# All turns of a four-phase kernel written out, its routing packed into fewer turns, and one VectorE block cut in three

## The chip, the cores and the metric

The kernel runs on one core of a Trainium2 chip. The metric is device time of the whole kernel in microseconds (us), one launch. The core has a matrix engine (TensorE, PE in the rows; its weight loads are told apart as PEld), a vector engine (VectorE, DVE), a scalar engine (ScalarE, ACT), GpSimd (POOL) and a sync engine that issues transfers (SyncE, SP). Each engine runs its own program, and the programs meet only at semaphores.

## The reference

The input is x, 8 sequences of 512 tokens with 128 features, in float32. Four steps follow one another, and each adds to x where the reference says so:

```
qkv = x @ w_qkv.T + b_qkv                      # phase 1: 16 heads of 8 features
x   = softmax(q k.T / sqrt(8) + alibi_causal_mask) v @ w_out.T + b_out
x   = shared FFN (squared relu) + routed experts, weighted by trunc(prob)   # the routed part is skipped when all weights are 0
qkv = x @ w_in.T                               # phase 3: Chebyshev attention, 11 orders, no softmax
kv  = sum over tokens of T_m(k) v ;  out = sum over d, m of beta_m T_m(q) kv
x   = ... light local attention: 4 windows of 128 tokens, 8 heads of 64, softmax
s   = x . routing_token ; 50 steps of coordinate descent ; top-k 256 (keys) and 128 (queries) of 512
x   = ... heavy attention of the 128 chosen queries to the 256 chosen keys, scattered back   # phase 4
```

The coordinate descent is a chain: each step needs the log-sum-exp of the step before. For 8 sequences there are 16 routings, and all 16 go through it together.

## The kernel before

Four functions with the same frame, `layer0`, `gates`/`routed_experts`, `layer1` and `heavy`, run one after another. In `layer0`, `layer1` and `heavy` a batch (one sequence) is worked on over several turns: in turn i the kernel does the attention of batch i, beside the projections ("front") of batch i+1, beside the norms of batch i+2. So there are turns -2 to 7. `pipelined` (L229) runs them on each engine: turns -2 and -1 are straight code, turns 0 to 5 are a hardware loop of three passes with two turns in its body (L237), turns 6 and 7 are straight again. In a looped turn the batch number is in a register, so the thresholds of semaphore waits are worked out in registers and the waits compare against them.

What an engine does in a turn, and in which order, is a plan: a list of named steps that all engines walk through, each taking the steps that concern it. For `layer0` the plan comes from a table of due times (`L0_AT`, `l0_plan`). For `layer1` it comes from `l1_plan` (L877). That function takes the five steps of each of the 4 local-attention windows (`GAPS`: scores, turned_scores, weigh, turn_out, project_out), and spreads the pieces of the next batch's front between them in the order of `FRONT`, by their `COST`. `BESIDE` puts the Chebyshev products of keys and queries behind certain steps, and `over` spreads the routing's slots over the steps of the turn.

The steps of `layer1` that matter below:

- `sum_keys` (L1116, TensorE): the sum over tokens of Chebyshev keys times values, in 4 parts that add up in one PSUM bank. When the fourth is done, VectorE copies the bank out and combines the 11 orders in 16 operations (L1382 to L1399), the last of them a transpose whose output the products `cheb_out` read. The bank is free for its next user when the transpose is done.
- `cheb_out` (L1131, TensorE): the Chebyshev outputs, into banks 4 to 7. The routing uses columns of bank 7, so the first of them waits in every turn for the routing's last step of that turn: `if i < B - 2: pe.wait_ge(r_made, i + 3)`.
- `local_q`, `local_k`, `local_v`: projections of the next batch's local attention, four each.
- `scores` (L1148, TensorE), then the row maximum (L1410) and its subtraction (L1412) on VectorE, `turned_scores` (L1155), the exponential on ScalarE, `weigh` (L1164), then on VectorE the reciprocal (L1420) and the normalisation (L1422), then `turn_out` (L1170, TensorE) turns the window's output, ScalarE copies it (L1274), and `project_out` (L1176).
- `cut`, `sum`, `rebase`: one step of the descent is a cut on VectorE (L1461: a minimum with a running sum) and a sum on TensorE (L1186: a 128x1 product that adds over partitions). After 7 of them (`INNER`) six small VectorE operations (L1464 to L1471) and an exponential on ScalarE (L1281) make a new base, the rebase. There are 7 rebases; before the change turns -1 to 5 have one each, with 7 cuts and 7 sums.
- `score`, `pick`, `place`: the final scores, then 32 picks on VectorE, each of which finds the 8 largest of a row (L1483) and replaces them (L1484), and the places of the chosen. Picks 0 to 13 stand in turn 6, 14 to 31 in turn 7.

## Time and profile before

| | us |
|---|---|
| median of 3 timed runs | 1257.0 (1254.84 to 1260.45) |
| profiled execution | 1244.2 |
| its span | 1242.5 |
| mean granted TensorE clock in it | 0.909 |
| first phase (`layer0`) | from 24 to 536 |
| gates, routed experts | 536 to 544 |
| third phase (`layer1`): setting up / turns -2 to 7 | 544 to 574 / 574 to 1071 |
| fourth phase (`heavy`) | 1071 to 1242 |

The times of the phases are those of the profiled execution, counted from the span's start. In the tables by stretch further down each row begins with a stretch from:to, which is a turn; then its length, the busy time and number of instructions of TensorE, of its weight loads, VectorE, ScalarE and GpSimd, the granted clock of TensorE (1.00 is full speed), the DMA engines' busy share and the GB/s that they moved. A row of a timeline is: start, duration, engine, line, operation, output<-inputs, shape, count, and in square brackets how long the engine stood idle before it and who released it; "issue" means that no engine is seen to have released it.

### The profile page before, as it was taken

Reading aid. Unit: us, or ns where it says so; the run is one execution under the profiler, and the core shown is the slowest. Engines: PE = TensorE matmul, PEld = TensorE weight load, DVE = VectorE, ACT = ScalarE, POOL = GpSimd, SP = SyncE. Lnnn points to the kernel's source line nnn. Section 1 sums busy time; section 2 is a strip of 40 time slices with the busy share of each in tenths; the row PEclk is TensorE's granted clock in tenths of the full one; section 3 lists DMA queues with packets and bytes.
Section 4 is the critical chain, followed back from the end, with each engine's and each line's share of the span. In section 5 each row is a group of like instructions: output and inputs, shape, how many; then the busy total and the mean of one; then the engine's idle time right before and its main releaser. Section 6 shows DMA issues by size and latency. Waiting matters only on the chain. (4 is left out here: it accounts for less than half of the span.)

```text
span 1242.5 us, 23097 instructions
## 1 busy us (share of the span) xinstructions
PE 1023.4 (82%) x7827; PEld 667.0 (54%) x7882; DVE 772.8 (62%) x2109; ACT 472.0 (38%) x829; POOL 44.5 (4%) x56
## 2 busy tenths in 40 slices
PE   1478897989798999829889898979898777699997
PEld 1224544444444455423556575656566456488886
DVE  6487775777577757167474656646564967565553
ACT  0115563647364745706234342415243211122321
POOL 4100000000000000010000000000000000000000
PEclk8579999999899999959899999989899885799998
DMA  7322303031212210000000000000000000000000
GB/s 178 81 53 42 67 15 70 27 55 40 45 38 45 54 28 3 1 1 3 1 2 1 1 3 1 1 3 2 1 1 4 1 1 1 1 10 17 8 17 17
DMA packets 34943, 29.13 MB, mean 23 GB/s; under 512 B 5248, under 2 KB 33632, under 8 KB 34816
## 3 DMA queue, kind: packets, MB, share of 16 engines
q1 hardware_dynamic: 30400, 23.84, 8.5%
q10 hardware_dynamic: 4416, 3.67, 1.1%
q8 instruction: 70, 1.15, 0.4%
q14 instruction: 57, 0.47, 0.1%
HBM read 18.10 MB, written 8.45 MB: 21 GB/s over the span
## 5 line engine op out<-in xcount | busy, mean ns | idle before, releaser
L654 DVE TENSOR_REDUCE l_mx<-ps 128x1 f32<-128x512 f32 (+3 forms) x352 | 214.3, 639 | 81.9 <-PE ps L492 77.6
L585 ACT ACTIVATE l_PT<-ps 128x512 f32<-128x512 f32 x320 | 181.2, 596 | 94.3 <-PE ps L512 90.8
L488 PE MATMUL ps<-l_kS,l_qS 128*128 128x256 bf16 (+3 forms) x489 | 124.4, 311 | 21.8 <-DVE l_mx L654 12.4
L508 PE MATMUL ps<-l_qS,l_kS 128*128 128x128 bf16 (+3 forms) x480 | 110.9, 300 | 0.4 <-ACT l_PT L585 0.2
L488 PEld LDWEIGHTS ps<-l_kS,l_qS 128*128 128x128 bf16 x512 | 44.4, 99 | 107.6 <-DVE l_mx L654 62.7
L492 PE MATMUL ps<-maskb,identb 128*128 128x128 bf16 (+2 forms) x352 | 88.9, 253 | 7.6 <-DVE l_mx L654 6.6
L512 PE MATMUL ps<-maskb,identb 128*128 128x256 bf16 (+1 forms) x320 | 81.7, 255 | 10.6 <-issue 5.7
L526 PE MATMUL ps<-l_PT,l_va 128*32 128x512 f32 (+3 forms) x1024 | 88.7, 442 | 1.7 <-ACT l_PT L585 1.7
L1164 PEld LDWEIGHTS ps<-l_lv,l_PT 128*128 128x128 f32 x512 | 65.2, 204 | 21.0 <-issue 14.5
L1164 PE MATMUL ps<-l_lv,l_PT 128*128 128x65 f32 x512 | 66.7, 287 | 6.8 <-issue 3.5
L508 PEld LDWEIGHTS ps<-l_qS,l_kS 128*128 128x128 bf16 x512 | 45.0, 100 | 48.8 <-issue 13.5
L1270 ACT ACTIVATE l_PT<-ps 128x1024 f32<-128x1024 f32 x32 | 32.7, 1022 | 96.0 <-PE ps L1155 96.0
L1410 DVE TENSOR_REDUCE l_mx<-ps 128x8 f32<-128x1024 f32 x32 | 39.2, 1225 | 32.3 <-PE ps L1148 28.8
L1274 ACT COPY l_oT<-ps 128x512 f32<-128x512 f32 x32 | 18.7, 583 | 100.9 <-PE ps L1170 100.9
L1369 DVE COPY l_lv<-ps 128x512 f32<-128x512 f32 x32 | 21.8, 681 | 51.6 <-PE ps L1106 49.7
L1148 PEld LDWEIGHTS ps<-l_lk,l_lq 64*128 64x128 f32 x512 | 36.2, 214 | 26.1 <-ACT l_oT L1274 13.5
L1148 PE MATMUL ps<-l_lk,l_lq 64*128 64x128 f32 x512 | 43.0, 315 | 6.0 <-issue 3.9
L1131 PE MATMUL ps<-l_tq,l_kvd 32*32 32x512 f32 x704 | 33.8, 753 | 15.1 <-DVE l_low L1471 14.2
L1170 PE MATMUL ps<-ident,l_o 128*128 128x128 f32 x128 | 22.9, 307 | 26.8 <-DVE l_o L1422 25.4
L1106 PE MATMUL ps<-wkvl,l_xlT 128*128 128x512 f32 x64 | 38.1, 679 | 6.2 <-ACT l_ob L1248 6.2
L1155 PEld LDWEIGHTS ps<-ident,l_below 128*128 128x128 f32 x256 | 29.7, 147 | 24.9 <-DVE l_below L1412 13.1
L1155 PE MATMUL ps<-ident,l_below 128*128 128x128 f32 x256 | 36.8, 290 | 7.1 <-DVE l_below L1412 6.7
(285 smaller groups left out, 1875.7 us busy)
## 6 DMA issues: line engine op xcount, KB each, us to landing
by_feature<-l_part SPq DMA_DIRECT2D x16, 384.0 KB, 2.5
l_qS<-by_feature SPq DMA_DIRECT2D x96, 64.0 KB
l_kS<-by_feature SPq DMA_DIRECT2D x96, 64.0 KB
out_dram<-xs SPq DMA_DIRECT2D x8, 256.0 KB, 2.3
w<-in_L_ffn_W_dram ACTq DMA_DIRECT2D x2, 256.0 KB, 11.4
nat<-in_L_ffn_wkv_heavy_dram SPq DMA_DIRECT2D x1, 512.0 KB, 10.4
xs<-in_L_attn_x_dram SPq DMA_DIRECT2D x1, 512.0 KB, 12.6
wkvl<-in_L_ffn_wkv_light_dram ACTq DMA_DIRECT2D x1, 512.0 KB, 7.7
```

The costliest lines, as they stand in the source:

```text
L488: pe.matmul(ps[:, n % 2, x * N:(x + 1) * N], lhsT=q[:, h, qt * P:(qt + 1) * P], rhs=k[:, h, 0:N], start=x == 0, stop=False)
L492: pe.matmul(diagonals, lhsT=g.identb[:], rhs=g.maskb[:, 0:1, :].to_broadcast([P, X, P]), start=False, stop=True).then_inc(scored, 1)
L508: pe.matmul(ps[:, bank, c:c + N], lhsT=kS[a][:, h, kt * P:(kt + 1) * P], rhs=qS[a][:, h, kt * P:S], start=c == 0, stop=False)
L512: pe.matmul(diagonals, lhsT=g.identb[:], rhs=g.maskb[:, 1:2, :].to_broadcast([P, len(blocks), P]), start=False, stop=True).then_inc(st_mad ...
L526: ins = pe.matmul(ps[32 * hh:32 * hh + 32, BANK_O + grp % 2, kt * P:S], lhsT=va[a][:, kt, 4 * grp + hh, :], rhs=PT[:, u % PT_SLOTS, c:c + ...
L585: act.activation(PT[:, n % PT_SLOTS, :], ps[:, BANK_S + n % SLOTS, :], ACT.Exp).then_inc(exped, 1)
L654: dve.tensor_reduce(mx[:, grp % 2, qt, heads[0]:heads[-1] + 1], ps[:, n % 2, 0:len(heads) * (qt + 1) * P].rearrange("p (h k) -> p h k", h= ...
L1106: ins = pe.matmul(full, lhsT=xlT[:, tok], rhs=g.wkvl[:, 512:1024], start=True, stop=True)
L1148: ins = pe.matmul(ps[:, par, c * P:(c + 1) * P], lhsT=lq[a][rows, c, tok], rhs=lk[a][rows, c, tok], start=True, stop=True)
L1155: ins = pe.transpose(ps[:, par, c * P:(c + 1) * P], below[:, par, c, :], g.ident[:])
L1164: ins = pe.matmul(ps[:, 2 + par, c * (HDL + 1):(c + 1) * (HDL + 1)], lhsT=PT[:, par, c * P:(c + 1) * P], rhs=lv[a][:, n, h, :], start=True ...
L1410: link(dve.tensor_reduce(mx[:], scores, AX.X, ALU.max))
```

## The change

There are four parts.

1. `pipelined` writes out all ten turns. The loop, its register and the parameter `j` go, every wait has a constant, and a plan is given the number of its turn.
2. `routing_slots` no longer gives each turn the same slots. The 56 slots of cuts, sums and rebases go 5 to turn -1, 11 each to turns 0 to 3 and 7 to turn 4. The score is in turn 5, and the picks are 10, 12 and 10 in turns 5, 6 and 7.
3. In `FRONT` the four `sum_keys` stand ahead of `local_k` 2 and 3. The combination is a piece of its own, `kv`, in three parts of 4, 3 and 9 operations, with one key projection between each. A new semaphore, `kv_copied`, frees the bank after the copy. The products of `BESIDE` stand one place earlier.
4. `cheb_out` waits for the reader of the last sum that stands ahead of it in the whole program: the rebase if it was a group's last, the next cut otherwise.

```
-    turn(-2, plan(False, False, True), 0)
-    turn(-1, plan(False, True, True), 1)
-    with eng.Fori(0, (B - 2) // 2) as j:
-        turn(j * 2, plan(True, True, True), 0, j)
-        turn(j * 2 + 1, plan(True, True, True), 1, j)
-    turn(B - 2, plan(True, True, False), 0)
-    turn(B - 1, plan(True, False, False), 1)
+    for i in range(-2, B):
+        turn(i, plan(i >= 0, -1 <= i < B - 1, i < B - 2, i), i % 2)
...
-EARLY_PICKS = 14
...
+FILL_SLOTS = 5
+TURN_SLOTS = 11
+PICKED = {B - 3: 10, B - 2: 12, B - 1: PICKS - 22}
+
+
+def routing_slots(i):
+
+    cuts = []
+    for k in range(OUTER):
+        cuts.append([f"cut {k * INNER}"])
+        for n in range(k * INNER, (k + 1) * INNER):
+            cuts.append([f"sum {n}", f"cut {n + 1}" if n % INNER < INNER - 1 else f"rebase {k}"])
+    done = FILL_SLOTS + TURN_SLOTS * i
+    if i == -1:
+        slots = [["fetch 0"]] + [[]] * 6 + [["spread 0"], [], [], ["spread 1"], [], ["start 0"], []] + cuts[:FILL_SLOTS]
+    elif i < B - 3:
+        slots = cuts[done:done + TURN_SLOTS]
...
+        first = sum(count for turn, count in PICKED.items() if turn < i)
+        slots = [[f"pick {n}"] for n in range(first, first + PICKED[i])]
+        if i == B - 3:
+            slots = [["score 0"], [], [], []] + slots
...
 FRONT = ([("turn_xn", 0), ("turn_xr", 0), ("cheb_k", 0), ("cheb_q", 0), ("cheb_v", 0)]
-         + [(name, c) for name in ("local_q", "local_k") for c in range(4)]
-         + [("sum_keys", t) for t in range(T)] + [("local_v", c) for c in range(3)] + [("cheb_out", n) for n in range(3)] + [("local_v", 3)]
+         + [("local_q", c) for c in range(4)] + [("local_k", 0), ("local_k", 1)] + [("sum_keys", t) for t in range(T)]
+         + [("kv", 0), ("local_k", 2), ("kv", 1), ("local_k", 3), ("kv", 2)] + [("local_v", c) for c in range(3)] + [("cheb_out", n) for n in range(3)] + [("local_v", 3)]
...
-COST = {"sum_keys": 0.75, "cheb_project": 0.5}
+COST = {"sum_keys": 0.75, "cheb_project": 0.5, "kv": 0}
...
-                            if i < B - 2:
-                                pe.wait_ge(r_made, i + 3)
+                            sums = summing.get("last", 0)
+                            if sums % INNER == INNER - 1:
+                                pe.wait_ge(r_made, sums // INNER + 2)
+                            else:
+                                pe.wait_ge(parted, sums + 2)
...
+                        if n == 0:
+                            dve.wait_ge(kv_prod, upto(b, T, T))
+                            dve.wait_ge(kvT_made, upto(b, 1, 0))
+                            sums = ps[:, bank_of["sum_keys", 0], 0:11 * 32].rearrange("p (n d) -> p n d", n=11)
+                            dve.tensor_copy(kvT[:], sums).then_inc(kv_copied, 1)
...
```

How the programs of the engines change is shown at three places; the numbers behind a name are line numbers of each kernel, which differ by a few. First TensorE in the first phase, at the end of a looped turn with an odd number, before: the shared FFN's last products (L544, L545), the row maxima's turning (L497), and the next turn's first scores (L508, L512).

```order
L545 MATMUL ps<-ws,l_h 128x128
L544 MATMUL ps<-wt,l_oT 128x128
L545 MATMUL ps<-ws,l_h 128x128
L495 REGISTER_ALU
L497 MATMUL ps<-identb,l_mpart 12x128 x4
L237 REGISTER_ALU
L237 COMPARE_AND_BRANCH
L508 MATMUL ps<-l_qS,l_kS 128x512
L512 MATMUL ps<-maskb,identb 128x128
```

And the same place after:

```order
L540 MATMUL ps<-ws,l_h 128x128
L539 MATMUL ps<-wt,l_oT 128x128
L540 MATMUL ps<-ws,l_h 128x128
L492 MATMUL ps<-identb,l_mpart 12x128 x4
L503 MATMUL ps<-l_qS,l_kS 128x512
L507 MATMUL ps<-maskb,identb 128x128
L503 MATMUL ps<-l_qS,l_kS 128x512
```

The branch and the register operations are gone between the two turns; the products stand in the same order.

Second TensorE in the third phase, at the key sums of a turn with windows, before: key sums L1116, key projections L1104, value projections L1106, the routing's sum L1186, scores L1148, turned scores L1155, projection of a window's output L1176.

```order
L1104 MATMUL ps<-l_xlT,wkvl 128x512
L1148 MATMUL ps<-l_lk,l_lq 128x128 x8
L1176 MATMUL ps<-wol,l_oT 128x128 x4
L1113 ISA
L1116 MATMUL ps<-l_tk,l_vc 32x352 x4
L1185 REGISTER_ALU
L1186 MATMUL ps<-l_part,l_kblk 128x1
L1116 MATMUL ps<-l_tk,l_vc 32x352 x8
L1155 MATMUL ps<-ident,l_below 128x128 x8
L1116 MATMUL ps<-l_tk,l_vc 32x352 x4
L1106 MATMUL ps<-wkvl,l_xlT 128x512
```

After (key sums L1112, key projections L1100, value projections L1102, turning of a window's output L1169, scores L1147, turned scores L1154, L1175, weighing L1163):

```order
L1112 MATMUL ps<-l_tk,l_vc 32x352 x4
L1169 MATMUL ps<-ident,l_o 128x128 x4
L1112 MATMUL ps<-l_tk,l_vc 32x352 x4
L1186 MATMUL ps<-l_part,l_kblk 128x1
L1147 MATMUL ps<-l_lk,l_lq 128x128 x8
L1175 MATMUL ps<-wol,l_oT 128x128 x4
L1112 MATMUL ps<-l_tk,l_vc 32x352 x4
L1186 MATMUL ps<-l_part,l_kblk 128x1
L1112 MATMUL ps<-l_tk,l_vc 32x352 x4
L1100 MATMUL ps<-l_xlT,wkvl 128x512
L1154 MATMUL ps<-ident,l_below 128x128 x8
L1100 MATMUL ps<-l_xlT,wkvl 128x512
```

The key sums now begin ahead of the turning of a window's output and two key projections follow them, where a value projection followed directly; of the routing's sums two stand among them, where one stood.

Third VectorE in the third phase's turn 6, ahead of the normalisation of a window's output, before: picks L1483 and L1484, Chebyshev products of keys L1356 and of queries L1364, normalisation L1420 and L1422.

```order
L1483 MAX l_top<-l_work 16x8
L1484 MATCH_REPLACE l_work<-l_top,l_work 16x512
L1364 SCALAR_TENSOR_TENSOR l_tq<-l_tq 128x512
L1483 MAX l_top<-l_work 16x8
L1484 MATCH_REPLACE l_work<-l_top,l_work 16x512
L1356 SCALAR_TENSOR_TENSOR l_tk<-l_tk 128x512
L1364 SCALAR_TENSOR_TENSOR l_tq<-l_tq 128x512
L1483 MAX l_top<-l_work 16x8
L1484 MATCH_REPLACE l_work<-l_top,l_work 16x512
L1420 RECIPROCAL l_rsum<-ps 128x8
L1422 TENSOR_TENSOR l_o<-ps,l_rsum 128x4x64 x2
```

After (picks L1484 and L1485, products L1353 and L1361, normalisation L1421 and L1423), in the same stretch of turn 6:

```order
L1353 SCALAR_TENSOR_TENSOR l_tk<-l_tk 128x512
L1484 MAX l_top<-l_work 16x8
L1485 MATCH_REPLACE l_work<-l_top,l_work 16x512
L1361 SCALAR_TENSOR_TENSOR l_tq<-l_tq 128x512
L1353 SCALAR_TENSOR_TENSOR l_tk<-l_tk 128x512 x2
L1484 MAX l_top<-l_work 16x8
L1485 MATCH_REPLACE l_work<-l_top,l_work 16x512
L1361 SCALAR_TENSOR_TENSOR l_tq<-l_tq 128x512
L1421 RECIPROCAL l_rsum<-ps 128x8
L1423 TENSOR_TENSOR l_o<-ps,l_rsum 128x4x64 x2
```

In the stretch shown, two picks stand ahead of the normalisation where three stood, and five of the Chebyshev products where three stood.

## Rows read from the trace of the kernel before

**Rows 1.** Busy time of each engine over the span, from the page

```profile
PE 1023.4 (82%) x7827; PEld 667.0 (54%) x7882; DVE 772.8 (62%) x2109; ACT 472.0 (38%) x829; POOL 44.5 (4%) x56
```

**Rows 2.** Table by stretch: first phase turns 1, 2, 5, 6; third phase -1, 1 to 7

```profile
153.30:210.30 57.00, 51.33 (x411) 28.31 (x418) 40.48 (x117) 31.86 (x57) 2.91 (x3) 0.97 0.19 45
210.30:271.00 60.70, 51.74 (x411) 28.32 (x418) 41.11 (x118) 31.85 (x57) 2.90 (x3) 0.94 0.19 39
389.90:445.60 55.70, 50.09 (x411) 27.18 (x418) 40.48 (x117) 31.84 (x57) 2.92 (x3) 1.00 0.21 47
445.60:497.30 51.70, 48.73 (x403) 27.22 (x410) 33.47 (x86) 28.44 (x50) 1.03 (x1) 0.97 0.01 3
574.00:613.00 39.00, 32.54 (x236) 17.57 (x235) 21.50 (x70) 14.27 (x30) 0.00 (x0) 0.87 0.01 2
666.90:721.30 54.40, 47.83 (x420) 33.68 (x416) 33.19 (x87) 20.34 (x34) 0.00 (x0) 1.00 0.01 2
721.30:778.90 57.60, 50.12 (x432) 35.97 (x434) 33.19 (x87) 20.39 (x34) 0.00 (x0) 0.97 0.01 2
778.90:836.00 57.10, 50.46 (x420) 34.64 (x416) 33.19 (x87) 20.34 (x34) 0.00 (x0) 0.94 0.01 2
836.00:895.30 59.30, 51.87 (x432) 36.02 (x434) 33.19 (x87) 20.29 (x34) 0.00 (x0) 0.94 0.01 2
895.30:949.70 54.40, 48.28 (x428) 34.21 (x426) 33.18 (x87) 20.34 (x34) 0.00 (x0) 1.00 0.01 1
949.70:1012.70 63.00, 51.78 (x422) 35.73 (x418) 48.16 (x102) 20.05 (x33) 0.00 (x0) 0.89 0.01 2
1012.70:1071.00 58.30, 37.64 (x200) 32.35 (x200) 43.64 (x87) 6.43 (x8) 0.00 (x0) 0.62 0.00 1
```

**Rows 3.** Line 237, TensorE's branches: first, third and fourth phase (ns min/median/max)

```profile
L237 PEldq COMPARE_BRANCH  x3: 83/3435/3525, 210.5 to 445.8; - x3
...
L237 PEldq COMPARE_BRANCH  x3: 79/3331/3852, 719.0 to 947.4; - x3
...
L237 PEldq COMPARE_BRANCH  x3: 76/222/231, 1123.7 to 1200.4; - x3
```

**Rows 4.** Timeline, TensorE behind the first phase's first return (idle before it in brackets)

```profile
214.76 0.31 PE L512 MATMUL ps<-maskb,identb 128*128 128x128 bf16 x1 [4.00 <-issue]
```

**Rows 5.** Timeline, turn -1 of the third phase: the combination and what follows

```profile
590.43 0.52 DVE L1382 COPY l_kvT<-ps 128x352 f32<-128x352 f32 x1 [1.06 <-PE ps L1116]
...
593.93 0.55 DVE L1399 STREAM_TRANSPOSE l_kvd<-l_kvT 128x352 f32<-128x352 f32 x1
...
594.71 0.58 PE L1186 MATMUL ps<-l_part,l_kblk 128*128 128x1 f32 x2 [3.07 <-DVE l_low L1461]
```

**Rows 6.** Timeline, turn 1 of the third phase: two waits of TensorE

```profile
701.47 0.66 PE L1170 MATMUL ps<-ident,l_o 128*128 128x128 f32 x4 [1.94 <-DVE l_o L1422]
...
705.38 1.22 DVE L1412 TENSOR_TENSOR l_below<-ps,l_mx 128x1024 f32<-128x1024 f32 x1
...
707.34 0.25 DVE L1471 TENSOR_SCALAR l_low<-l_s,l_col 128x64 f32<-128x64 f32 x1
...
707.85 0.72 PE L1131 MATMUL ps<-l_tq,l_kvd 32*32 32x512 f32 x16 [2.46 <-DVE l_low L1471]
```

**Rows 7.** Line 1186, the routing's sums

```profile
L1186 PE MATMUL ps<-l_part,l_kblk x98: 167/250/371, 585.5 to 932.5; 128*128 128x1 f32 x98
```

**Rows 8.** Lines 1483 and 1484, the two operations of a pick

```profile
L1483 DVE MAX8 l_top<-l_work x31: 671/672/683, 966.4 to 1061.2; 8x8 f32<-8x512 f32 x16, 16x8 f32<-16x512 f32 x15
...
L1484 DVE MATCH_REPLACE8 l_work<-l_top,l_work x31: 662/664/665, 967.2 to 1062.0; 8x512 f32<-8x512 f32 x16, 16x512 f32<-16x512 f32 x15
```

**Rows 9.** Timeline, turn 6 of the third phase: TensorE turns a window's output

```profile
973.77 1.12 PE L1170 MATMUL ps<-ident,l_o 128*128 128x128 f32 x4 [3.99 <-DVE l_o L1422]
...
992.50 1.12 PE L1170 MATMUL ps<-ident,l_o 128*128 128x128 f32 x4 [5.01 <-DVE l_o L1422]
```

**Rows 10.** Timeline, turn 7 of the third phase: VectorE before the last window's normalisation

```profile
1037.50 0.21 DVE L1420 RECIPROCAL l_rsum<-ps 128x8 f32<-128x8 f32 x1 [2.35 <-issue]
```

More of the change, by code:

```diff
@@ L836 @@
 PICKS = KEEP[0] // 8
-EARLY_PICKS = 14
-def routing_slots(front, second):
-    if front:
-        slots = [] if second else [["fetch 0"]] + [[]] * 6 + [["spread 0"], [], [], ["spread 1"], [], ["start 0"], []]
-        slots.append(["cut 0"])
-        for k in range(INNER):
-            slots.append([f"sum {k}", f"cut {k + 1}" if k < INNER - 1 else "rebase 0"])
-    elif second:
-        slots = [["score 0"], [], [], []] + [[f"pick {n}"] for n in range(EARLY_PICKS)]
-    else:
-        slots = [[f"pick {n}"] for n in range(EARLY_PICKS, PICKS)] + [["place 0"], ["place 1"]]
+FILL_SLOTS = 5
[12 more added lines that the diff above has]
+        slots = cuts[done:done + TURN_SLOTS]
+    else:
+        first = sum(count for turn, count in PICKED.items() if turn < i)
+        slots = [[f"pick {n}"] for n in range(first, first + PICKED[i])]
+        if i == B - 3:
+            slots = [["score 0"], [], [], []] + slots
+        elif i == B - 1:
+            slots += [["place 0"], ["place 1"]]
     return [[(name, int(n)) for name, n in (step.split() for step in slot)] for slot in slots]
@@ L1060, in _, with turn @@
             pe.wait_ge(ones_set, 5)
-            def turn(i, plan, a, j=None):
+            summing = {}
+            def turn(i, plan, a):
                 nxt = 1 - a
                 last = {}
-                for name, n in FRONT if j is not None or i >= 0 else ():
+                for name, n in (piece for piece in FRONT if piece[0] != "kv") if i >= 0 else ():
                     if name == "cheb_out":
```

145 lines of the change are left out of this document (66 added, 79 removed).

## The prediction, on record before the run

> **What bounds the kernel now.** I read the busy table first. TensorE is busy for 82% of the span and VectorE for 62% [rows 1]: TensorE is the bound, and time is won where its idle time goes or where it leaves its low clock. The totals say nothing on where that is, so the next view is the table by stretch, one row for each of the turns that tell most [rows 2]. Each row is a turn's length, then the busy time of TensorE, its weight loads, VectorE, ScalarE and GpSimd, each with its count, and the granted clock. The reader is to see three things there. The two halves of the same loop body take different times: in the first phase 57.0 us in turn 1 and 60.7 in turn 2, in the third 54.4 and 57.6, the longer one right behind the loop's return. VectorE has 21 us to spare in the third phase's looped turns (33.2 of 54.4 busy), and 15 in turns 6 and 7, which hold all the picks (48.2 and 43.6 busy). And turns 6, 7 and -1 have the lowest clock, 0.89, 0.62 and 0.87. Then I went to the loop's own line [rows 3], and last to the timelines at places where TensorE waits inside a turn [rows 4 to 10].
>
> The profiled execution took 1244.2 us, 12.8 under the median of the timed runs, 1257.0. Nothing in the profile explains that distance; I make the sum against the profile and carry its difference over to the median.
>
> **Loop returns go.** TensorE's branch at the loop's end occurs three times in each phase: one falls through in 0.08 us, the two that are taken last 3.4 and 3.5 us in the first phase, 3.3 and 3.9 in the third, and 0.22 and 0.23 in the fourth, whose body is shorter [rows 3]. Behind the first of them TensorE idles for 4.00 us, for which no engine is named [rows 4]. By the table, turn 2 less turn 1 is 60.7 - 57.0 = 3.7 us in the first phase and 57.6 - 54.4 = 3.2 in the third [rows 2]. Two returns each: -7.4 and -6.4 (bounds -3.7, if the next turn makes up half, and -8, the whole idle twice; -3.2 and -7.8 for the third). The fourth phase's two are 0.45 together: -0.5. Written out, a turn's last instruction is followed by the next turn's first with nothing between.
>
> The Trainium skill's page "Advanced Engine Details and Errata", section Control Flow Timing, gives about 108 ns for a compare-and-branch. By it the four long returns would be worth an estimated 0.4 us together, not 13.8. The rows disagree, and they decide.
>
> **Register waits go.** In looped turns every semaphore threshold is computed in a register first; none is left after. Only one comparison prices that: the first phase's turn 6, straight, takes 51.7 us with 48.73 of TensorE work, turn 5, looped, 55.7 with 50.09 [rows 2]. Of the 4.0 us, 1.4 are work that turn 6 lacks, so up to 2.6 a turn could be registers; but turn 6 also has 7 us less VectorE work and hardly a DMA. Bounds 0 and -16 for six turns; I take -0.7 a turn, -4, since TensorE's wait for VectorE or ScalarE hides most of what its sequencer does ahead of it. In the third phase I take nothing beyond the returns, and the low-clock time that follows a stall: turns 3 and 4 are 57.1 - 54.4 = 2.7 and 59.3 - 54.4 - 3.2 = 1.7 us above turn 1, at a granted clock of 0.94 against 1.00 [rows 2]. Half of that goes: -2.2 (0 to -4.4).
>
> **Key sums ahead, combination in three.** Today a VectorE block of 16 operations, from the copy out of the bank at 590.43 to the end of the transpose at 594.48, stands as one piece [rows 5]. Behind it queue a cut of the routing and, in turns with windows, the normalisation of window 1's output. TensorE's next sum waits 3.07 us for the cut in turn -1 [rows 5], and the turning of that output waits 1.94 us in turn 1 [rows 6]. Moved ahead of two key projections and cut into 4, 3 and 9 operations, the block lets VectorE's other work in between, and it ends before the value projections begin. For the 1.94 us I take 1.7 in five of the six looped turns: -8.5 (0, if the wait comes back elsewhere, to -9.7). In turn -1 the 3.07 us goes with some of the time at the low clock: -4 (0 to -6).
>
> **The wait at the Chebyshev outputs.** In each looped turn TensorE's first output product waits for the turn's rebase, since they share a bank: 2.46 us in turn 1, the rebase's six small operations queued on VectorE behind a 1.22 us subtraction and ended at 707.59 [rows 6]. After, it waits only for whoever reads the last sum placed ahead of it. With 11 slots a turn this is a rebase again in turns 0 and 4, so nothing there; a cut in turns 1 and 2, which stands behind the same subtraction and saves some 0.8 of the rebase's 1.0 (707.59 less the subtraction's end): -1.6; in turn 3 the rebase is a slot earlier: -2.4. Sum -4.0 (0 to -7.4, as if the wait went in three turns).
>
> **Routing packed into fewer turns.** All 49 sums and their cuts exist before and after; turns 0 to 4 get 10 more between them (7 each before; 10, 9, 10, 9, 7 after), at 0.25 us of TensorE each [rows 7] and a little waiting: 0.3 each, +3 (0 to +10, at 1 us each). VectorE's part, a cut for each, fits in its free 21 us.
>
> **Picks over three turns.** A pick is MAX8 and MATCH_REPLACE8, 0.67 and 0.66 us, with a short load between: about 1.42 us [rows 8]. 14 stand in turn 6 and 18 in turn 7; after, 10, 12 and 10 in turns 5, 6 and 7.
> Turn 5 gains 10 x 1.42 = 14 us of VectorE and the score, and loses some 3.5 of routing: 33.2 becomes 44 of 54 us [rows 2]. What waits then is what waits in turn 6 today, the turning of a window's output, 3.99 and 5.01 us [rows 9], because picks stand ahead of that window's normalisation. In turn 5 I estimate 1.5 and 3.8 us for the same, against which its output wait (2.4) and some low-clock time go: +1.5 (-2 to +10).
> Turn 6 loses two picks (2.8 us), the score, and the block ahead of window 1's normalisation; it takes 63.0 us with 51.78 of TensorE at 0.89 [rows 2], so 11 us could go. I take -7 (0 to -12).
> Turn 7 hides its picks: VectorE idles 2.35 us before the last window's normalisation [rows 10], so 8 fewer of them save only the first one's delay: -1.5 (0 to -6).
>
> **Sum.** -7.4 - 6.4 - 0.5 - 4 - 2.2 - 8.5 - 4 - 4.0 + 3 + 1.5 - 7 - 1.5 = -41.0: 1203.2 for a profiled execution, and 1257.0 - 41.0 = 1216 for the median. The likeliest case's own range, with the terms' bounds partly cancelling, is 1198 to 1232.
>
> **Rivals.**
> A. Register operations are on TensorE's path in every looped turn, so the first phase's turns run at turn 6's pace: -16 in place of -4, 1204. For it: turn 6 idles for 3.0 us, turn 5 for 5.6 [rows 2]. Against: turn 6 has less to wait for.
> B. Waits change places: cuts, sums and combination queue on the same VectorE, so the -8.5 and -4.0 come back as waits at sums, and turn 5 pays for its picks as turn 6 does (63.0 - 54.4 = 8.6 for 14 picks and the score, so about +6 for 10, 4.5 over my term). With turn 6 at -5 that is 1216 + 12.5 + 4.5 + 2 = 1235; with it at 0, 1240. For it: turn 6 shows picks turning into TensorE waits. Against: VectorE's free 21 us in turns 0 to 4.
> C. Slower. The written-out programs of the first and third phase are more than twice as long, and TensorE stops for its instructions as it does at a taken branch, 3.5 us a time. At one stop in each of the 12 turns that were looped, 12 x 3.5 = 42 us eats the whole gain; from there it is slower, and two stops a turn give 1216 + 84 = 1300. Against: turn 6 of the first phase is straight code today and has 3.0 us of idle in all [rows 2].
> The Trainium skill's "Runtime: NRT & Kernel Launch", section Instruction fetch mechanics, says that fetch runs ahead in sequence and is hidden, while a taken branch to a target outside the loaded window stalls: that speaks against C. The long returns of the long bodies beside 0.23 us for the short one agree with it [rows 3].
> D. The idle at a return is not the branch's: something is late at a turn's boundary in any case (the row maxima's way through DRAM, say). Then the -13.8 stays out: 1230. Against: turn 1 has the same boundary ahead of it without a return and is 3.7 us shorter.
>
> **How the numbers follow.** The forecast 0.60; A 0.13; B 0.18; C 0.04; D 0.05. A measurement of this kernel can't tell less than about 0.5% (6.3 us) from no change. The forecast, A and D are faster; of B I count 0.12 faster and 0.06 within 0.5%, for a case in which turn 5 costs its bound of +10 as well. So faster 0.90, same 0.06, slower 0.04. The range runs from 1194, below A and near the forecast's lower bounds, to 1242, above B: outside lie C, the worst of B and the best of A.
>
> **What would show it.** No branch rows on TensorE, and turns 2 and 4 of the first and third phase as long as turns 1 and 3; TensorE's wait at the turning of window 1's output under 0.5 us in turns 0 to 4; a wait at the first Chebyshev output left in turns 0 and 4 only; turn 5 at about 56 us, turn 6 at 56, turn 7 at 57. Long idle of TensorE without a releaser inside straight turns would show C; waits that now end in cuts and sums, at a smaller gain, would show B; first-phase turns of 53 us would show A.

## The result, and the profile after

The changed kernel took 1209.85 us, median of 4 runs (1205.85 to 1217.38), against 1255.92 of the kernel before beside it: ratio 0.9649, 95% interval 0.9601 to 0.9697. In a second series, 6 runs, it was 1207.71 and 0.961 (0.9569 to 0.9652). The forecast was 1216, a ratio of 1216 / 1257.0 = 0.967, so about 41 us of gain where some 46 came. The profiled execution took 1213.47 us with a span of 1211.7 at a granted clock of 0.909; that is only 30.7 less than the profile before, and part of this section is about why.

The page's first row after (busy time, share of the span, count), to be laid beside [rows 1]:

```profile
PE 1028.5 (85%) x7882; PEld 673.5 (56%) x7882; DVE 771.2 (64%) x2109; ACT 472.3 (39%) x829; POOL 44.6 (4%) x56
```

TensorE does the same work in a shorter span; its share rises from 82 to 85%. (The first profile before has 7827 matmul records and this one 7882; the 55 that are missing all belong to the first phase.) The table by stretch, of the turns that [rows 2] shows and in the same order (first phase turns 1, 2, 5, 6; third phase turns -1, 1 to 7; columns: stretch, length, busy time of TensorE, its weight loads, VectorE, ScalarE, GpSimd, then granted clock, DMA share, GB/s):

```profile
158.90:216.80 57.90, 51.98 (x418) 28.53 (x418) 40.98 (x119) 31.90 (x57) 2.91 (x3) 0.97 0.22 42
216.80:274.80 58.00, 51.99 (x418) 28.56 (x418) 40.88 (x119) 31.90 (x57) 2.91 (x3) 0.97 0.22 45
384.50:440.20 55.70, 52.34 (x418) 28.17 (x418) 40.81 (x118) 31.95 (x57) 2.91 (x3) 0.97 0.20 46
440.20:492.00 51.80, 49.28 (x410) 27.24 (x410) 33.59 (x87) 28.58 (x50) 1.03 (x1) 0.96 0.01 2
568.00:599.70 31.70, 27.40 (x230) 15.39 (x229) 19.73 (x60) 14.00 (x28) 0.00 (x0) 1.00 0.01 3
652.10:704.80 52.70, 48.81 (x431) 34.73 (x430) 33.70 (x93) 20.09 (x34) 0.00 (x0) 1.00 0.00 1
704.80:758.50 53.70, 50.25 (x431) 35.12 (x430) 33.80 (x93) 20.12 (x34) 0.00 (x0) 0.97 0.01 1
758.50:809.70 51.20, 48.73 (x430) 34.66 (x428) 34.36 (x98) 20.35 (x35) 0.00 (x0) 1.00 0.00 1
809.70:863.50 53.80, 49.43 (x427) 35.13 (x426) 32.90 (x85) 20.30 (x34) 0.00 (x0) 0.97 0.01 2
863.50:918.10 54.60, 48.40 (x413) 33.74 (x412) 43.54 (x97) 19.95 (x33) 0.00 (x0) 0.97 0.01 2
918.10:974.10 56.00, 49.87 (x413) 34.74 (x412) 44.58 (x94) 20.11 (x33) 0.00 (x0) 0.94 0.00 1
974.10:1035.70 61.60, 42.56 (x217) 36.72 (x216) 33.87 (x67) 6.44 (x8) 0.00 (x0) 0.55 0.00 1
```

In the first phase turns 1 and 2 are now equally long (57.9 and 58.0 against 57.0 and 60.7), while turns 5 and 6 have not moved (55.7 and 51.8 against 55.7 and 51.7). In the third, turn -1 is down from 39.0 to 31.7 at full clock, turns 1 to 4 from 54.4, 57.6, 57.1, 59.3 to 52.7, 53.7, 51.2, 53.8, turn 5 stands, turn 6 is down from 63.0 to 56.0 (from 61.8, counted as in the table below), and turn 7 has not gained. The third phase's turns are cut here at their first scores, and in [rows 2] up to 1.8 us away from there; over turns 1 to 4 the sum before is 228.4 either way.

At the boundary between turns 1 and 2 of the first phase, where [rows 4] has 4.00 us of idle, TensorE's timeline now runs on (start, duration, engine, line, operation, shape, count, idle before it and its releaser):

```profile
216.90 0.39 PE L492 MATMUL ps<-identb,l_mpart 128*12 128x128 bf16 x4 [0.78 <-DVE xs L670]
...
217.22 0.39 PE L503 MATMUL ps<-l_qS,l_kS 128*128 128x512 bf16 x1
```

The first scores of turn 2 follow the row maxima's turning without any idle. The next rows need one thing set right: the plan counts a turn's windows from 0 to 3, and the turning that [rows 6] shows, which the prediction and the expectations call window 1's, is the third of its turn, so window 2's. In the third phase, TensorE's timeline of turn 1 (first two rows), turn 3 and turn 4, to be laid beside [rows 6]:

```profile
686.25 0.66 PE L1169 MATMUL ps<-ident,l_o 128*128 128x128 f32 x4 [0.34 <-DVE l_o L1423]
...
691.84 0.72 PE L1130 MATMUL ps<-l_tq,l_kvd 32*32 32x512 f32 x16 [1.67 <-DVE l_low L1462]
...
796.77 2.35 PE L1130 MATMUL ps<-l_tq,l_kvd 32*32 32x512 f32 x64
...
848.95 3.21 PE L1130 MATMUL ps<-l_tq,l_kvd 32*32 32x512 f32 x64 [2.46 <-DVE l_low L1472]
```

The turning of window 2's output waits 0.34 us where it waited 1.94. The first Chebyshev output waits 1.67 in turn 1, for a cut (L1462) instead of the rebase; in turn 3 it does not wait; in turn 4 it still waits 2.46 us for the rebase (L1472), and in turn 0 2.61. In turn -1 the wait of 3.07 us of [rows 5] has become the longest of several, 1.07:

```profile
586.60 0.38 PE L1186 MATMUL ps<-l_part,l_kblk 128*128 128x1 f32 x2 [1.07 <-DVE l_low L1462]
```

The turning of a window's output in turn 5 (two rows) and turn 6 (two rows), answering to [rows 9]:

```profile
885.66 0.66 PE L1169 MATMUL ps<-ident,l_o 128*128 128x128 f32 x4 [1.70 <-DVE l_o L1423]
...
899.96 0.66 PE L1169 MATMUL ps<-ident,l_o 128*128 128x128 f32 x4 [2.72 <-DVE l_o L1423]
...
941.17 0.66 PE L1169 MATMUL ps<-ident,l_o 128*128 128x128 f32 x4 [1.82 <-DVE l_o L1423]
...
955.88 1.07 PE L1169 MATMUL ps<-ident,l_o 128*128 128x128 f32 x4 [1.98 <-DVE l_o L1423]
```

Turn 5 now has two such waits, 1.70 and 2.72 us; turn 6 has 1.82 and 1.98 where it had 3.99 and 5.01. And in turn 7 VectorE idles 4.7 to 5.3 us before each window's normalisation, where it idled 3.70, 2.35, 1.08 and 0.03 us before the four of them; the 2.35 of [rows 10] belongs to the second, not to the last. One of them after:

```profile
1013.01 0.21 DVE L1421 RECIPROCAL l_rsum<-ps 128x8 f32<-128x8 f32 x1 [5.34 <-issue]
```

Eight picks less there are eight picks' worth of more idle, not a shorter turn.

The sum over the whole, from one instruction to the same one in the two kernels, for the first pair of profiles and for a second pair taken later:

| from - to | forecast | first pair | second pair |
|---|---|---|---|
| start to the end of turn -1 of the first phase | 0 | 97.3 to 98.9: +1.6 | 97.6 to 99.5: +1.9 |
| first phase, turns 0 to 6 | -11.4 | 400.2 to 393.4: -6.8 | 402.1 to 390.3: -11.8 |
| from there to turn 0 of the third phase | -4 | 113.0 to 105.1: -7.9 | 114.5 to 105.2: -9.3 |
| third phase, turns 0 to 6 | -23.6 | 400.4 to 376.6: -23.8 | 400.3 to 373.0: -27.3 |
| turn 7, to the first scores of the fourth phase | -1.5 | 75.5 to 77.9: +2.4 | 77.7 to 75.0: -2.7 |
| from there to the end | -0.5 | 156.0 to 159.8: +3.8 | 160.7 to 159.8: -0.9 |
| sum | -41.0 | -30.7 | -50.1 |

The forecast of the third phase's turns, the sum of seven terms, agrees with both pairs to 4 us. The pairs differ from one another where the granted clock does: the first profile before happened to have a short tail (below).

The third row of that table is mostly turn -1. Here it is by itself, from the turning of its inputs to turn 0's first scores: before, in a kernel with the changed routing but the old order of the key sums, in one with the changed order but the old routing (both among the experiments below), and in the changed kernel (turn -1 is straight code in all four):

```profile
573.00:610.60 37.60, 31.36 (x221) 16.56 (x221) 19.69 (x68) 14.13 (x28) 0.00 (x0) 0.86 0.01 2
```

```profile
564.60:598.50 33.90, 30.38 (x215) 15.59 (x215) 18.09 (x58) 13.66 (x27) 0.00 (x0) 0.85 0.01 3
```

```profile
563.40:596.50 33.10, 29.19 (x219) 15.46 (x219) 19.78 (x73) 14.10 (x28) 0.00 (x0) 0.95 0.01 3
```

```profile
567.00:597.50 30.50, 26.26 (x215) 14.44 (x215) 18.00 (x58) 13.87 (x27) 0.00 (x0) 1.00 0.01 3
```

Turn -1 is 7.1 us shorter, and both parts of the change share in it: the routing alone (4 sums in this turn in place of 7) takes 3.7 us off, the order alone 4.5. Of the 7.1 only 2.0 are idle time; the rest is busy time, of three sums that are gone and of a granted clock of 1.00 in place of 0.86.

### The profile page after: what moved, and what is told of

It reads as the page before. It is cut to its first block and busy times, and to the rows that moved or that the text cites. A ratio compares the mean times of both kernels' runs of the same rounds, so it can differ in the third digit from the quotient of the medians.

```text
span 1211.7 us, 20892 instructions
## 1 busy us (share of the span) xinstructions
PE 1028.5 (85%) x7882; PEld 673.5 (56%) x7882; DVE 771.2 (64%) x2109; ACT 472.3 (39%) x829; POOL 44.6 (4%) x56
## 5 line engine op out<-in xcount | busy, mean ns | idle before, releaser
L483 PE MATMUL ps<-l_kS,l_qS 128*128 128x256 bf16 (+3 forms) x512 | 133.7, 316 | 26.6 <-DVE l_mx L646 12.8
L503 PE MATMUL ps<-l_qS,l_kS 128*128 128x384 bf16 (+3 forms) x512 | 122.1, 306 | 0.1
L1163 PEld LDWEIGHTS ps<-l_lv,l_PT 128*128 128x128 f32 x512 | 67.4, 209 | 21.6 <-issue 13.7
L1163 PE MATMUL ps<-l_lv,l_PT 128*128 128x65 f32 x512 | 68.6, 292 | 6.5 <-ACT l_PT L1270 3.3
L503 PEld LDWEIGHTS ps<-l_qS,l_kS 128*128 128x128 bf16 x512 | 45.1, 100 | 41.1 <-ACT l_PT L580 11.4
L1147 PEld LDWEIGHTS ps<-l_lk,l_lq 64*128 64x128 f32 x512 | 35.5, 211 | 18.3 <-ACT l_oT L1274 15.0
L521 PEld LDWEIGHTS ps<-l_PT,l_va 128*32 128x32 f32 x1024 | 23.4, 108 | 38.3 <-issue 28.2
L1154 PEld LDWEIGHTS ps<-ident,l_below 128*128 128x128 f32 x256 | 31.5, 153 | 23.6 <-DVE l_below L1413 13.2
L1147 PE MATMUL ps<-l_lk,l_lq 64*128 64x128 f32 x512 | 42.1, 310 | 2.7 <-ACT l_oT L1274 2.7
L576 ACT COPY l_mT<-ps 12x512 bf16<-12x512 bf16 x32 | 18.2, 568 | 66.5 <-PE ps L492 39.6
L1154 PE MATMUL ps<-ident,l_below 128*128 128x128 f32 x256 | 38.0, 297 | 5.9 <-DVE l_below L1413 5.6
L1175 PE MATMUL ps<-wol,l_oT 128*128 128x128 f32 x256 | 41.1, 310 | 0.0
## 6 DMA issues: line engine op xcount, KB each, us to landing
w<-in_L_ffn_W_dram ACTq DMA_DIRECT2D x2, 256.0 KB, 11.2
```

The source lines that it names most:

```text
L483: pe.matmul(ps[:, n % 2, x * N:(x + 1) * N], lhsT=q[:, h, qt * P:(qt + 1) * P], rhs=k[:, h, 0:N], start=x == 0, stop=False)
L503: pe.matmul(ps[:, bank, c:c + N], lhsT=kS[a][:, h, kt * P:(kt + 1) * P], rhs=qS[a][:, h, kt * P:S], start=c == 0, stop=False)
L521: ins = pe.matmul(ps[32 * hh:32 * hh + 32, BANK_O + grp % 2, kt * P:S], lhsT=va[a][:, kt, 4 * grp + hh, :], rhs=PT[:, u % PT_SLOTS, c:c + ...
L1147: ins = pe.matmul(ps[:, par, c * P:(c + 1) * P], lhsT=lq[a][rows, c, tok], rhs=lk[a][rows, c, tok], start=True, stop=True)
L1154: ins = pe.transpose(ps[:, par, c * P:(c + 1) * P], below[:, par, c, :], g.ident[:])
L1163: ins = pe.matmul(ps[:, 2 + par, c * (HDL + 1):(c + 1) * (HDL + 1)], lhsT=PT[:, par, c * P:(c + 1) * P], rhs=lv[a][:, n, h, :], start=True ...
```

## The experiments

**What the written-out turns alone bring.** Two kernels start from the kernel before and change nothing but its turns.

```
-    turn(-2, plan(False, False, True), 0)
...
-    with eng.Fori(0, (B - 2) // 2) as j:
...
+    for i in range(-2, B):
+        turn(i, plan(i >= 0, -1 <= i < B - 1, i < B - 2), i % 2)
```

> The kernel before with all turns written out in all phases, and nothing else of the change: old routing, old order of the key sums, old combination. My theory: the four long loop returns go (2 x 3.7 in the first phase, 2 x 3.2 in the third) and little else, so 1256 - 14 to - 18, about 1240, ratio 0.986 to 0.990; in the profile the turns behind a return (2 and 4 of the first and third phase) come down to the length of turns 1 and 3, and the waits of 1.9 us (turning of window 1's output) and 2.4 us (first Chebyshev output) stay. Rival 1, register waits: also the looped turns that have no return ahead of them lose 2 us or more of TensorE idle each, 1225 or less, ratio under 0.978. Rival 2, the idle at a return was something that is late in any case: 1254 to 1258, ratio over 0.997.

Measured: 1239.03 us (6 runs), ratio 0.9844 (0.9805 to 0.9883), 18 us under the kernel before. Turns 1, 3, 4 and 5 of its third phase in the table by stretch:

```profile
661.20:715.60 54.40, 48.28 (x425) 34.23 (x424) 33.19 (x87) 20.29 (x34) 0.00 (x0) 1.00 0.00 1
770.00:824.40 54.40, 48.29 (x425) 34.23 (x424) 33.18 (x88) 20.29 (x34) 0.00 (x0) 1.00 0.00 1
824.40:881.50 57.10, 50.96 (x427) 35.19 (x426) 33.19 (x88) 20.29 (x34) 0.00 (x0) 0.94 0.01 1
881.50:937.30 55.80, 49.69 (x425) 34.92 (x424) 33.17 (x87) 20.29 (x34) 0.00 (x0) 0.97 0.00 1
```

Length less busy time is 6.1 us in every one of them, with and without a former return ahead. The looped turn 5 of [rows 2] has 54.40 - 48.28 = 6.12 as well. So the register waits of such a turn cost TensorE nothing in this phase, and what went is the idle at the returns and the low clock behind them. In the first phase turns 0 to 6 came to 391.4 us against 400.2 and 402.1, that is -9 to -11. Turns 0 to 5 have 3.6 to 5.8 us of idle each, where turns without a return had 4.5 to 7.3 and those with one 8.3 to 11.2. The first profile before has 7 records less in each of these turns, so its idle times are too long; the second profile before (`before_again` below) has them all. Its looped turn 3, and the same turn written out:

```profile
271.20:326.80 55.60, 50.86 (x418) 27.14 (x418) 40.30 (x117) 31.73 (x57) 2.92 (x3) 1.00 0.23 49
```

```profile
270.60:326.50 55.90, 52.33 (x419) 28.40 (x420) 40.86 (x118) 31.96 (x57) 2.90 (x3) 0.97 0.19 44
```

There the four looped turns that have no return idle for 4.5 to 4.8 us, which lies inside the written-out turns' 3.6 to 5.8: no price of register waits can be seen in this phase either. The waits of 1.9 and 2.4 us stay, as expected. The same rows show something on the clock: with idle time equal to 0.05 us, a turn takes 54.4 at a granted clock of 1.00, 55.8 at 0.97 and 57.1 at 0.94.

```
-    with eng.Fori(0, (B - 2) // 2) as j:
-        turn(j * 2, plan(True, True, True), 0, j)
-        turn(j * 2 + 1, plan(True, True, True), 1, j)
+    with eng.Fori(0, 1) as j:
+        for k in range(B - 2):
+            turn(j * (B - 2) + k, plan(True, True, True), k % 2, j)
...
```

> The kernel before with the loop's body holding all six turns and the loop making one pass: the register waits of the looped turns stay, no return is taken. My theory, by which registers cost little: the same as with all turns written out within 0.3%, about 1241. Rival, register waits are on TensorE's path: it stays above the written-out kernel by 2 us for each of the six turns of the first phase, 12 us or 1%.

Measured: 1234.94 us (6 runs), ratio 0.9823 (0.9791 to 0.9854). This did not become the test that it was meant to be. Its trace has no register operation at the waits (none at line 1185, where the kernel before has one ahead of every sum of a looped turn): with one pass the loop variable is a constant, so the thresholds seem to have been worked out when the kernel was built. What it shows is a second kernel without returns, within the first one's interval, whose one branch in each phase falls through:

```profile
L237 PEldq ALU_OP  x3: 36/36/39, 442.5 to 1188.6; - x3
L237 PEldq COMPARE_BRANCH  x3: 76/80/88, 442.6 to 1188.7; - x3
```

Against branches of 3.3 to 3.9 us in [rows 3], 0.08 us. The price of the register waits rests on the idle rows above alone.

**Order of the key sums, and the split.** One kernel has the old order with the parts of the combination directly behind one another, and the Chebyshev products in their old places.

```
-         + [("local_q", c) for c in range(4)] + [("local_k", 0), ("local_k", 1)] + [("sum_keys", t) for t in range(T)]
-         + [("kv", 0), ("local_k", 2), ("kv", 1), ("local_k", 3), ("kv", 2)] + [("local_v", c) for c in range(3)] + ...
+         + [(name, c) for name in ("local_q", "local_k") for c in range(4)]
+         + [("sum_keys", t) for t in range(T)] + [("kv", n) for n in range(3)]
+         + [("local_v", c) for c in range(3)] + ...
```

> The changed kernel with the key sums behind all four key projections again, the three parts of the combination directly behind one another, and the Chebyshev products where they were. My theory: the wait of about 1.9 us at the turning of window 1's output is back in turns 0 to 5, and some of turn -1's gain of 7 us goes: 10 to 16 us above the changed kernel, ratio to the kernel before 0.973 to 0.978. Rival, what counts is the shorter routing and the written-out turns, and VectorE has room for the block anyway: within 4 us of the changed kernel, 0.965 to 0.968.

Measured: 1222.09 us (6 runs), ratio 0.9733 (0.9699 to 0.9767), 12 to 14 us above the changed kernel. TensorE's timeline at the turning of window 2's output, in turn 1 and in turn 5:

```profile
689.34 0.66 PE L1170 MATMUL ps<-ident,l_o 128*128 128x128 f32 x4 [1.75 <-DVE l_o L1424]
...
906.87 1.11 PE L1170 MATMUL ps<-ident,l_o 128*128 128x128 f32 x4 [4.29 <-DVE l_o L1424]
```

The wait is back, 1.75 us in turn 1 and 1.7 to 1.9 in turns 0 to 4; in turn 5, where picks now stand ahead of it as well, it is 4.29 us, and in turn 6 2.50 and 4.29. With the new order turn 5 keeps 2.72 of its 4.29. As this kernel also moves the Chebyshev products back, these could be the cause instead of the order. VectorE's row at the start of the combination in turn 1 speaks against it:

```profile
683.55 0.53 DVE L1381 COPY l_kvT<-ps 128x352 f32<-128x352 f32 x1 [0.35 <-PE ps L1113]
```

VectorE has finished its products and idles 0.35 us for the last key sum (1.14 in turns 0 and 2 to 4); from there to the normalisation it is busy, with the combination above all. So it is the combination's place that makes the wait. The second kernel keeps the new order and takes back the split alone.

```
-         + [("kv", 0), ("local_k", 2), ("kv", 1), ("local_k", 3), ("kv", 2)]
+         + [("kv", 0), ("kv", 1), ("kv", 2), ("local_k", 2), ("local_k", 3)]
...
```

> The changed kernel with the three parts of the combination directly behind one another, ahead of key projections 2 and 3; order of the key sums as changed. My theory: the order does most of it (the block ends ahead of the value projections either way), and the split little: turns 0 to 4 within 0.5 us of idle of the changed kernel (2.5 to 4.4). Rival, the split does it: the 1.9 us wait at the turning of window 1's output is back, idle of turns 0 to 4 up by 1.4 each, as in the kernel with the old order.

One run: 1218.63 us, with a long first phase (399.1 us for its turns 0 to 6, whose code is the changed kernel's). Its turns 1 and 3 in the third phase:

```profile
657.30:710.00 52.70, 48.99 (x431) 34.81 (x430) 33.71 (x93) 20.08 (x34) 0.00 (x0) 1.00 0.01 1
763.70:814.80 51.10, 48.63 (x431) 34.63 (x430) 34.36 (x97) 20.22 (x35) 0.00 (x0) 1.00 0.01 1
```

They are the changed kernel's, 52.7 and 51.2, to 0.1 us, and so are all its turns 0 to 6 (376.3 us against 376.6). The split into three parts does nothing for the time; the order does it.

**The routing.** One kernel undoes the packing and the spread of the picks.

```
-FILL_SLOTS = 5
-TURN_SLOTS = 11
-PICKED = {B - 3: 10, B - 2: 12, B - 1: PICKS - 22}
+FILL_SLOTS = 8
+TURN_SLOTS = 8
+PICKED = {B - 2: 14, B - 1: PICKS - 14}
...
```

> The changed kernel with the routing as before: one group of 8 slots in each of turns -1 to 5, score and 14 picks in turn 6, 18 picks in turn 7, and so a rebase ahead of the Chebyshev outputs in each of turns -1 to 5. My theory: turns 1, 2 and 3 pay for the rebase's wait again (0.8 to 2.4 each), turn 6 is 5 to 7 us longer, turn 5 about as long, and turns 0 to 4 get 10 sums back (-3): 6 to 10 us above the changed kernel, ratio 0.970 to 0.973. Rival, the packing of 11 slots a turn is what it costs and the picks bring nothing, since waits move to turn 5: equal or faster than the changed kernel, 0.965 or less.

Measured: 1216.61 us (6 runs), ratio 0.9683 (0.9652 to 0.9714), 7 to 9 us above the changed kernel by the medians, though the interval overlaps that of the changed kernel's first series. The first Chebyshev output waits 2.46 us for the rebase in every turn from 0 to 5; turn 1:

```profile
690.52 2.34 PE L1130 MATMUL ps<-l_tq,l_kvd 32*32 32x512 f32 x64 [2.46 <-DVE l_low L1472]
```

By turns: 3 and 6 are longer than in the changed kernel (54.1 and 60.2 against 51.2 and 56.0), turn 5 is shorter (52.7 against 54.6), 0, 1, 2 and 4 differ by 0.5 or less; turn -1 is longer by 2.6 (33.1 against 30.5). Since written-out turns alone give 0.9844, the order of the key sums is worth 1.6% with the old routing (0.9844 to 0.9683), and the routing 1.1% with the old order (0.9844 to 0.9733), but the two together 2.0 to 2.3%. The 0.4 to 0.7% that are lacking are no more than the intervals leave open, 0.3 to 0.5 each way for every ratio; whether the two gains get in each other's way is not settled. The next two kernels change the number of picks in turns 5, 6 and 7 alone.

```
-PICKED = {B - 3: 10, B - 2: 12, B - 1: PICKS - 22}
+PICKED = {B - 3: 0, B - 2: 14, B - 1: PICKS - 14}
...
-        if i == B - 3:
+        if i == B - 2:
             slots = [["score 0"], [], [], []] + slots
```

> The changed kernel, packed routing with 11 slots a turn, but the score and 14 picks in turn 6 and 18 in turn 7 as before: turn 5 has no routing at all. My theory: turn 5 comes down from 54.6 us with 6.2 idle to about 51 with 3, turn 6 goes up from 56.0 with 6.1 to about 60 with 8; the sum is within 1 us of the changed kernel. Rival, the spread of picks over three turns is what the routing's part is worth: turn 6 at 61.8 and turn 5 unchanged, 5 us or more slower.

One run, 1211.04 us; turns 5 and 6:

```profile
860.90:909.70 48.80, 46.60 (x413) 32.43 (x412) 30.84 (x67) 19.95 (x33) 0.00 (x0) 1.00 0.01 1
909.70:970.10 60.40, 52.41 (x413) 36.44 (x412) 46.63 (x99) 20.04 (x33) 0.00 (x0) 0.89 0.01 2
```

Turn 5 without any routing is 48.8 us with 2.2 idle, turn 6 with 14 picks and the score 60.4 with 8.0: 109.2 together, against 54.6 + 56.0 = 110.6 in the changed kernel, 107.1 in its second profile. Spreading the picks over three turns brings nothing by itself; what shortens turn 6 is given out in turn 5. What the routing's part of the change gains comes from turn -1 (2.6 us), from turn 3 (2.9) and from turn 5 having no sums left (52.7 to 48.8).

```
-PICKED = {B - 3: 10, B - 2: 12, B - 1: PICKS - 22}
+PICKED = {B - 3: 7, B - 2: 7, B - 1: PICKS - 14}
```

> The changed kernel with 7, 7 and 18 picks in turns 5, 6 and 7 in place of 10, 12 and 10. My theory: turn 7 hides its picks (with 10 of them its length is the same as with 18), so 8 more there cost up to 1.5, while turns 5 and 6 lose 3 and 5 picks of 1.42 us and idle 1 to 2 us less each: 3 us faster than the changed kernel, ratio 0.961 to 0.965; turn 7 between 59 and 62 us. Rival: in turn 7 the picks sit ahead of the placing of the chosen, which the fourth phase waits for, and come out at the end: turn 7 longer by 5 us or more, the whole no faster.

Measured: 1210.22 us (4 runs), ratio 0.9624 (0.9574 to 0.9674): not to be told from the changed kernel. Turns 5, 6 and 7:

```profile
864.00:918.50 54.50, 49.64 (x411) 34.27 (x410) 39.30 (x88) 19.93 (x33) 0.00 (x0) 0.94 0.01 2
918.50:972.10 53.60, 48.30 (x413) 33.88 (x412) 38.07 (x80) 20.02 (x33) 0.00 (x0) 0.97 0.00 1
972.10:1033.00 60.90, 39.91 (x217) 34.70 (x216) 44.85 (x90) 6.44 (x8) 0.00 (x0) 0.62 0.00 1
```

Turn 7 takes 60.9 us with 18 picks (VectorE busy for 44.9) and took 61.6 with 10 (33.9). TensorE waits 1.15 us at each turning of that turn in both, so the picks are hidden there, and the rival's price in turn 7 is refuted. That the whole is no faster, as the rival also said, came true. The idle time of turn 5 fell as expected, from 6.2 to 4.9, but its clock was 0.94 instead of 0.97, and the turn is as long as before.

**The tail.** The last turn of the fourth phase took 22.0 us in the first profile before and 26.6 in the changed kernel, with the same instructions.

```
-            pipelined(pe, turn, heavy_plan)
+            looped(pe, turn, heavy_plan)
...
+def looped(eng, turn, plan):
...
+    with eng.Fori(0, (B - 2) // 2) as j:
+        turn(j * 2, plan(True, True, True), 0, j)
+        turn(j * 2 + 1, plan(True, True, True), 1, j)
```

> The changed kernel with the fourth phase looped again as before, three passes of two turns; all else as changed. In the profiles of the changed kernel and of the four kernels that have no return in this phase, the last turn of the fourth phase takes 26.6 us with 8.6 idle, in the kernel before 22.0 with 7.9, while each turn ahead of it is 0.1 to 0.2 shorter. My theory: TensorE's low clock at the end depends on how the work ahead of it falls, and the loop's two short returns and register waits bring the old tail back: last turn 22.0, others 19.1 to 19.2, some 3.5 us faster than the changed kernel. Rival: the tail has nothing to do with the loop (each profile caught it differently): last turn 26.6, or a value between, and a time within 1 us of the changed kernel or above it.

Measured: 1209.22 us (4 runs), ratio 0.9616 (0.9573 to 0.9658), the changed kernel's own time. The tail in the first profile before, and in this kernel (table by stretch, columns as above):

```profile
1220.50:1242.50 22.00, 14.07 (x85) 12.10 (x84) 8.27 (x16) 2.90 (x4) 0.00 (x0) 0.76 0.08 25
```

```profile
1172.80:1199.40 26.60, 17.93 (x85) 15.91 (x84) 8.28 (x16) 2.90 (x4) 0.00 (x0) 0.61 0.07 20
```

The same 85 products are busy for 14.07 us at a clock of 0.76 or for 17.93 at 0.61. The other turns are 19.0 to 19.2, as they were in the loop, so my theory on the tail is refuted. The kernel before, profiled again, says what it was:

> The kernel before once more, one profile. If the tail of 22.0 us in its first profile was a chance of the clock, as the looped fourth phase with 26.6 suggests, it is 26.6 here or another value, and the first phase's turns differ by a microsecond or two from the first profile; if something in the kernel before makes it, it is 22.0 again. The idle times of TensorE in turns 0 to 6 of the third phase should come out the same in either case, 5.7 to 8.4 and 10.7.

One run, 1254.59 us, and the tail:

```profile
1226.20:1252.90 26.70, 17.98 (x85) 15.96 (x84) 8.27 (x16) 2.90 (x4) 0.00 (x0) 0.61 0.07 20
```

The kernel before has the long tail too, as all profiles but the first have (13 of 14, 26.6 or 26.7 us), and the 22.0 was a chance of the clock. That is 4.7 of the 15 us by which the profile's gain (30.7) fell short of the medians' (46.1). TensorE's idle in turns 0 to 6 of the third phase was 6.2, 7.9, 5.7, 6.9, 5.7, 6.1 and 10.7, against 6.2, 8.4, 5.7, 7.9, 6.2, 6.1 and 10.7 in the first profile: turns 1, 3 and 4 differ, by 0.5 to 1.0, and the others not at all.

**The wait that is left.** In the changed kernel the first Chebyshev output waits in turns 0, 1, 2 and 4, and not in turn 3, whose last sum happens to have its reader one slot earlier. An empty slot at the end of each turn does the same for all: `over` spreads 12 slots where it spread 11, so all of them come a little earlier and the last one place earlier.

```
-        slots = cuts[done:done + TURN_SLOTS]
+        slots = cuts[done:done + TURN_SLOTS] + [[]]
...
```

> The changed kernel with an empty slot behind the 11 slots of each of turns 0 to 4, so that the last sum and its reader stand one slot earlier, as turn 3's do in the changed kernel. There TensorE waits at the first Chebyshev output 2.61, 1.67, 1.67, 0 and 2.46 us in turns 0 to 4. My theory: the wait belongs to the last sum's reader queued behind the subtraction of window 3; a slot earlier it is done in time, and turns 0, 1, 2 and 4 lose 1.5 to 2.5 us each like turn 3: 6 to 8 us faster than the changed kernel, ratio 0.958 to 0.961. Rival: the outputs wait for VectorE's queue anyway (the copy of the value projections stands behind the same subtraction), or the denser slots wait elsewhere: a wait of over 1 us stays in these turns and the time within 2 us of the changed kernel.

Measured: 1195.92 us (4 runs), ratio 0.9512 (0.9475 to 0.9548), 12 us under the changed kernel beside it. Turns 0 to 4:

```profile
594.60:645.20 50.60, 48.90 (x431) 34.90 (x430) 35.01 (x97) 20.48 (x35) 0.00 (x0) 1.00 0.00 1
645.20:695.30 50.10, 48.54 (x431) 34.70 (x430) 33.80 (x93) 20.33 (x34) 0.00 (x0) 1.00 0.01 1
695.30:746.20 50.90, 48.88 (x433) 34.82 (x432) 33.90 (x93) 20.23 (x34) 0.00 (x0) 1.00 0.01 1
746.20:797.10 50.90, 48.58 (x431) 34.75 (x430) 34.34 (x97) 20.36 (x35) 0.00 (x0) 1.00 0.01 1
797.10:847.10 50.00, 47.72 (x424) 34.27 (x424) 32.96 (x85) 20.37 (x34) 0.00 (x0) 1.00 0.01 2
```

The changed kernel's 266.1 us, profiled beside it, became 252.5. The four waits are gone (turn 1: no idle in brackets any more at either place):

```profile
678.70 0.66 PE L1169 MATMUL ps<-ident,l_o 128*128 128x128 f32 x4
...
682.33 2.35 PE L1130 MATMUL ps<-l_tq,l_kvd 32*32 32x512 f32 x64
```

They summed to 8.4 us. The other 5 are busy time that went (247.5 to 242.6 us): the clock is at 1.00 in all five turns, and in both profiles of the changed kernel it was at 0.97 in three of them.

> The same with 7, 7 and 18 picks in turns 5, 6 and 7, which took turn 6 from 56.0 to 53.5 us. My theory: the two add up, 8 to 10 us under the changed kernel, about 1201, ratio 0.955 to 0.959. Rival: within 3 us of the changed kernel, since time won in one turn is given back as low clock in the next.

Measured: 1193.74 us (6 runs), ratio 0.95 (0.9466 to 0.9535), the fastest of all, but not to be told from the one without the moved picks. They do not add up: turn 6 went from 55.3 to 53.5 us and turn 5 from 53.1 to 54.6, with less idle (4.8 against 6.2) at a lower clock (0.94 against 1.00). Beside both, the changed kernel:

> The changed kernel once more, beside the two above on the same chip: ratio 0.961 to 0.969; in its profile the last turn of the fourth phase 26.6 us again, by either theory.

1207.71 us and 0.961, as told above, and a tail of 26.6.

## Why the prediction was right, step by step

- **Loop returns** (-14.3 with the fourth phase) and the low clock behind them (-2.2): right. The written-out turns alone gave 18 us: 9 to 11 in the first phase, where -7.4 was forecast, and 6.9 in the third, where it was -6.4 and -2.2. Rival D is refuted: where the 4.00 us stood there is no idle without a return.
- **Register waits** (-4): the term should have been 0. Idle time of looped turns without a return (5.7 to 6.2 us) is that of written-out turns, 6.1, in the third phase, and in the first it is 4.5 to 4.8 in the complete profile before against 3.6 to 5.8. The 5.6 and 3.0 us that rival A rests on come from a profile that lacks records in both turns; the complete one has 4.8 and 2.7, and turn 6 has less work of VectorE, as the row also allowed. Rival A falls with it. What registers cost by themselves was not measured, since the kernel made for it lost them.
- **Key sums ahead** (-8.5 for five turns): right in size. The wait went down from 1.94 to 0.34 us in turn 1 and to 0.2 or nothing in the other turns from 0 to 4, and idle of turns 0 to 5 by 8.7 with the old routing (written-out turns against the kernel with the old routing) and by 8.0 with the new. But half of the reason was wrong. The prediction gave it to the order and the split; the order alone does it.
- **Turn -1** (-4): right for what it counts, as the order alone took 4.5 off. What the sum left out is the routing's part: three sums, two cuts and a rebase leave this turn, for which the prediction has no term, and turn -1 came down by 7.1. The rest of the 7.9 and 9.3 in the table lies ahead of turn -1.
- **The wait at the outputs** (-4.0): right in size. Turns 0 to 4 waited 11.8 us together before and 8.4 after, -3.4. The last part of the prediction expected it in turns 0 and 4 only and so forgot what the term itself leaves in turns 1 and 2: 2.46 - 0.8 = 1.66, measured 1.67.
- **Ten more sums** (+3): too dear. From the old routing to the new, turns 0 to 4 came down by 3.4 us while the waits at the outputs fell by 3.9, so the sums cost some 0.5.
- **Turn 5** (+1.5): 54.4 became 54.6 and 53.1; the waits that were estimated at 1.5 and 3.8 came out at 1.70 and 2.72. **Turn 6** (-7): from 61.8 to 56.0 and 54.0, counted between the same instructions.
- **Turn 7** (-1.5): 0 within the clock's spread (+2.4 and -2.7), its picks hidden, as the rows said; the first pick's delay could not be seen. The 57 us that the prediction gives it as a sign did not come: 61.6, at a clock of 0.55.
- **Rival B** did not come: no new wait stands at sums but one of 1.07 us in turn -1. **Rival C** is refuted: in the turns that were looped there is no long idle without a releaser (none above 1.2 us), and the written-out kernel is faster.

The median came 6 us under the forecast. The mechanisms of the large terms were right, but that the sum came so close is in part luck: the registers' -4 and turn 7's -1.5 did not come, while the routing's share in turn -1 (some 3 us), the sums' +3 and the first phase's returns (1 to 3 us more than forecast in the written-out kernel) made up for them. Single runs of the changed kernel lie between 1205.85 and 1217.38 in the first series, so what remains is not settled further.
